# Gate matmuls with high and low weights side by side, changed engine orders, and two more banks in the tail

**Profile.** How to read it: one execution, slowest core, us unless ns; L and a number is a source line. 1 busy time by engine, 2 the same in 40 slices (tenths; PEclk the granted TensorE clock), 3 DMA queues, 4 the chain that set the end, 5 groups by cost and what they waited for, 6 DMA issues and landing times.

```text
span 258.9 us, 4051 instructions
## 1 busy us (share of the span) xinstructions
PE 239.3 (92%) x1143; PEld 152.0 (59%) x1143; DVE 172.6 (67%) x445; ACT 111.7 (43%) x215; POOL 134.9 (52%) x168
## 2 busy tenths in 40 slices
PE   8889999799998697899999998999999999997994
PEld 3336775557566567666678785644444445683772
DVE  0377977987899459978457932367777676225983
ACT  2487433762488563612767122244545444210000
POOL 3069931954164986686789720045677676710000
PEclk9999999999999799999999999999999999999999
DMA  4992990497029110137939955788999982019994
GB/s 122 331 320 78 300 302 14 172 269 130 0 109 218 46 65 22 43 110 128 180 116 161 263 182 91 89 197 167 195 173 162 204 163 74 26 51 302 362 404 181
DMA packets 52100, 42.19 MB, mean 163 GB/s; under 512 B 30318, under 2 KB 42095, under 8 KB 52080
## 3 DMA queue, kind: packets, MB, share of 16 engines
q1 hardware_dynamic: 35824, 26.70, 36.0%
q0 software_dynamic: 9808, 14.95, 25.9%
q10 hardware_dynamic: 6448, 0.29, 2.2%
HBM read 29.14 MB, written 14.88 MB: 170 GB/s over the span
## 4 chain that ended last, share of the span: by engine, by line
PE 27%; POOL 23%; DVE 18%; issue 13%; DMA 11%; ACT 3%; SPq 2%; ACTq 2%; POOLq 1%; DVEq 0%
POOL rows_x L437 10%; POOL pairs_y L504 10%; DMA xt_sb<-x_t_dram 3%; PE bank L1047 3%; PE bank L1023 3%; PE bank L1248 2%; PE bank L1113 2%; DVE negmax L741 2%; DMA w_sb<-pairs_y 2%; PE bank L1114 2%; PE bank L1115 2%; DVE ptl_sb L756 2%; DVE x_sb L841 2%; PE bank L1211 2%; PE bank L1209 2%
## 5 line engine op out<-in xcount | busy, mean ns | idle before, releaser
L504 POOL DMA_INDIRECT pairs_y<-ye_sb,dest_i x39 | 39.3, 1007 | 37.6 <-DVE dest_i L961 27.2
L1248 PE MATMUL bank<-w_sb,xs_sb 128*128 x156 | 40.1, 379 | 1.0 <-DMA xs_sb<-rows_x 1.0
L437 POOL DMA_INDIRECT rows_x<-xs_sb,slot_i x32 | 32.2, 1006 | 15.0 <-issue 8.4
L1113 PE MATMUL bank<-ptl_sb,xth_sb 128*128 128x512 f32 (+1 forms) x72 | 29.1, 404 | 1.6 <-DVE x_sb L841 1.6
L966 DVE TENSOR_TENSOR he_sb<-ge_sb,bank 128x256 bf16<-128x256 f32 x39 | 16.4, 420 | 19.2 <-ACT ge_sb L672 18.3
L672 ACT ACTIVATE ge_sb<-bank 128x256 f32<-128x256 f32 x39 | 14.9, 382 | 30.2 <-PE bank L1248 26.7
L1114 PE MATMUL bank<-pth_sb,xth_sb 128*128 128x512 f32 (+1 forms) x72 | 26.7, 371 | 0.0
L1115 PE MATMUL bank<-pth_sb,xtl_sb 128*128 128x512 f32 (+1 forms) x72 | 26.7, 370 | 0.0
L1264 PE MATMUL bank<-w_sb,het_sb 128*128 x78 | 23.4, 381 | 1.4 <-DVE het_sb L971 1.4
L447 POOL TENSOR_TENSOR xtl_sb<-xt_sb,xth_sb 128x512 fp32r<-128x512 f32 x16 | 20.3, 1285 | 4.4 <-ACT xth_sb L583 4.4
L1248 PEld LDWEIGHTS bank<-w_sb,xs_sb 128*128 128x128 bf16 x156 | 13.7, 98 | 10.9 <-issue 1.9
(11 more groups left out here) (198 smaller groups left out, 548.5 us busy)
## 6 DMA issues: line engine op xcount, KB each, us to landing
x_sb<-x_dram SPq DMA_DIRECT2D x4, 1024.0 KB, 9.6
xt_sb<-x_t_dram SPq DMA_DIRECT2D x4, 1024.0 KB, 5.4
w_sb<-w_t_dram POOLq DMA_DIRECT2D x8, 512.0 KB, 8.7
w_sb<-pairs_y SPq DMA_DIRECT2D x16, 256.0 KB, 5.9
out_dram<-x_sb SPq DMA_DIRECT2D x16, 256.0 KB, 6.4
w_sb<-w_t_dram POOLq DMA_DIRECT2D x8, 256.0 KB, 9.8
rows_x<-wqk_sb SPq DMA_DIRECT2D x8, 136.0 KB, 5.0
ctxb_sb<-ctx_t_dram SPq DMA_DIRECT2D x2, 512.0 KB, 8.0
```

Of the source, the lines that this page charges most:

```text
L437: pool.indirect_dma_start(out=rows_x, out_offset=bass.IndirectOffsetOnAxis(ap=slot_i[:, k, b * T + t:b * T + t + 1], axis=0), in_=rows_sb[ ...
L504: pool.indirect_dma_start(out=pairs_y, out_offset=bass.IndirectOffsetOnAxis(ap=dest_i[:, i:i + 1], axis=0), in_=ye_sb[:, i % YRING, :], in ...
L1113: nc.tensor.matmul(O[t % 2][:, m], xth_sb[:, c, cols], ptl_sb[:, c, m], start=(c == 0), stop=False)
L1248: mm = nc.tensor.matmul(HE[r][:, :], xet_sb[:, i % RING, c, :], w13_sb[:, bass.ds(experts[i], 1), c, :], start=(c == 0), stop=(c == NC - 1))
```

**Timings so far.**

- median of three runs: 259.95 us
- the profiled execution's own time: 260.6 us
- its span in the profile: 258.9 us
- TensorE busy: 239.3 us (92%)
- VectorE busy: 172.6 us (67%)
- GpSimd busy: 134.9 us (52%)
- ScalarE busy: 111.7 us (43%)
- GpSimd's sends of rows (L437), batches 1 to 3: 105.73 to 150.94 us
- first expert matmul (L1248): 158.83 us
- TensorE done with six shared products (L1211): 234.4 us

**Reference program.**

```python
x = x + xattn(layernorm(x), ctx)      # x (4,512,512), ctx (4,512,256)
x = x + moe(layernorm(x))

def xattn(h, ctx):                    # per batch
    q, k = ctx @ Wq.T + bq, ctx @ Wk.T + bk        # width 128
    return h @ softmax(q @ k.T).T                  # (512,512)

def moe(xt):                          # 2048 tokens, 8 experts, top 2, hidden 256
    scores = sigmoid(xt @ gate.T)
    sel = top_k(scores + expert_bias, 2)
    # each chosen token, scaled by its score, bf16, through its expert:
    #   silu(xb @ w1e.T) * (xb @ w3e.T) @ w2e.T
    # shared expert, float32: silu(xt @ sw1.T) * (xt @ sw3.T) @ sw2.T
    return shared + sum of the two chosen experts
```

**Patch.** The gate's high and low weights stand side by side in one array of 16 columns, so that a batch takes eight matmuls instead of twelve; the two halves of the result are summed by the small matmul that also turns it. The exponential now comes behind the turn, so each gate has two ScalarE steps. The addition of epsilon to the variance moves from VectorE to GpSimd. Orders change on GpSimd, ScalarE and VectorE. The tail has eight banks for the shared product instead of six.

```diff
@@ gate, TensorE
-        nc.tensor.matmul(GB[0:E, :], gateh_sb[:, c, :], xnl_sb[b][:, c, :], start=(c == 0), stop=False)
-        nc.tensor.matmul(GB[0:E, :], gateh_sb[:, c, :], xnh_sb[b][:, c, :], start=False, stop=False)
-        mm = nc.tensor.matmul(GB[0:E, :], gatel_sb[:, c, :], xnh_sb[b][:, c, :],
+        nc.tensor.matmul(GB[0:2 * E, :], gatep_sb[:, c, :], xnl_sb[b][:, c, :], start=(c == 0), stop=False)
+        mm = nc.tensor.matmul(GB[0:2 * E, :], gatep_sb[:, c, :], xnh_sb[b][:, c, :],
@@ gate_turn
-        mm = nc.tensor.transpose(GB[:, t * E:(t + 1) * E], zc_sb[0:E, t * P:(t + 1) * P], ident_f[0:E, 0:E])
+        mm = nc.tensor.matmul(GB[:, t * E:(t + 1) * E], zc_sb[0:2 * E, t * P:(t + 1) * P], fold_sb[:, :],
+                              start=True, stop=True)
@@ ScalarE
-    nc.scalar.activation(zc_sb[0:E, :], GB[0:E, :], ACT.Exp, scale=-1.0).then_inc(zt_ready, 1)
+    nc.scalar.activation(zc_sb[0:2 * E, :], GB[0:2 * E, :], ACT.Copy).then_inc(zt_ready, 1)
+
+def gate_exp(b):
+    act.wait_ge(zt_done, b + 1)
+    nc.scalar.activation(expz[:, :, :], GB[:, 0:T * E].rearrange("p (t e) -> p t e", e=E), ACT.Exp,
+                         scale=-1.0).then_inc(zexp_ready, 1)
@@ GpSimd: variance plus epsilon, and row sums tile by tile in batch 0
+    nc.gpsimd.tensor_scalar(var[:, g], stat[:, g, 1], EPS, 1.0, ALU.add, ALU.mult).then_inc(var_made, 1)
+    pool.wait_ge(var_made, b + 1)
...
+        if b == 0:
+            pool.wait_ge(rinv_ready, t + 1)
@@ GpSimd: order around the last batch
+normalise(3)
+rstds(3, stat1, stat1_ready, var1, var1_made, rstd1, rstd1_ready)
+shifts(3)
 send_rows(0, 0, 2)
-normalise(3)
-rstds(3, var1, var1_ready, rstd1, rstd1_ready)
-shifts(3)
-x_lo(3, 0, 2)
-send_rows(0, 2, T)
-x_lo(3, 2, T)
+x_lo(3, 0, 3)
+send_rows(0, 2, 3)
+x_lo(3, 3, T)
+send_rows(0, 3, T)
@@ ScalarE, loop over batches
+    if j == 0:
+        x_hi(0, 0, 2)        # was one call ahead of the loop
...
-    shift_x(j, 0, 2)
+    shift_x(j, 0, 1)
+    if j >= 1:
+        x_out(j - 1, 0, 2)
+    shift_x(j, 1, 2)
...
     if 1 <= j < B - 2:
+        gate_out(j - 1)
+    x_hi(j + 1, 1, T - 1)
+    if 1 <= j < B - 2:
         gate_exp(j - 1)
@@ VectorE
-maxes(0)
+maxes(0, 0, 3)
+sum_of(0)
+maxes(0, 3, T)
+for t in range(1, T):
+    sum_of(t)
...
     if j == 0:
+        x1(0, 0, 1)
         ln1_stats(1, 0, T)
         ln1_end(1)
         gate_parts()
-    x1(j, 0, 1)
     if j >= 1:
         x_out(j - 1, 0, 2)
+        x1(j, 0, 1)
...
-w_lo(0, NC)
 x1(B - 2, 2, 3)
+w_lo(0, 2)
 p_out(B - 1, 0, T)
 x1(B - 2, 3, T)
+w_lo(2, NC)
 top2(B - 3)
...
+shared_gate(0, 1)
 top2(B - 1)
-shared_gate(0, 1)
 positions(B - 1)
@@ banks of the tail
-SY = [bank[4], bank[7], bank[5], bank[6], bank[2], bank[3]]
+SY = [bank[at] for at in (4, 7, 5, 6, 2, 3, 0, 1)]
```

More of the change, by code:

```diff
@@ L81, in build @@
         gate_sb = sb("gate_sb", [P, NC, E])
-        gateh_sb = sb("gateh_sb", [P, NC, E], F32R)
-        gatel_sb = sb("gatel_sb", [P, NC, E], F32R)
+        gatep_sb = sb("gatep_sb", [P, NC, 2 * E], F32R)
+        fold_sb = sb("fold_sb", [2 * E, E])
         bias_sb = sb("bias_sb", [P, E])
@@ L102, in build @@
         mhalf = sb("mhalf", [P, T])
-        eps = sb("eps", [P, T])
         rstd1 = sb("rstd1", [P, G])
@@ L228, in build @@
             sem(n) for n in ("pv_done", "ln1_ready", "xshift_ready", "x1_ready", "xn_ready"))
-        gate_done, zt_done, expz_ready, top_ready = (sem(n) for n in ("gate_done", "zt_done", "expz_ready", "top_ready"))
+        gate_done, zt_done, top_ready = (sem(n) for n in ("gate_done", "zt_done", "top_ready"))
         xs0_pool, xs0_act, xs1_act = sem("xs0_pool"), sem("xs0_act"), sem("xs1_act")
         dve_step = sem("dve_step")
-        var1_ready, rstd1_ready, shift1_made, var2_ready, rstd2_ready = (
-            sem(n) for n in ("var1_ready", "rstd1_ready", "shift1_made", "var2_ready", "rstd2_ready"))
-        zt_ready = sem("zt_ready")
+        stat1_ready, var1_made, rstd1_ready, shift1_made = (
+            sem(n) for n in ("stat1_ready", "var1_made", "rstd1_ready", "shift1_made"))
+        stat2_ready, var2_made, rstd2_ready = (sem(n) for n in ("stat2_ready", "var2_made", "rstd2_ready"))
+        zt_ready, zexp_ready = sem("zt_ready"), sem("zexp_ready")
         rank_done, pos_ready, no_ready, fill_ready, table_ready, dest_ready = (
@@ L363, in _ @@
             nc.gpsimd.memset(mhalf[:, :], -0.5).then_inc(const_made, 1)
-            nc.gpsimd.memset(eps[:, :], EPS).then_inc(const_made, 1)
             nc.gpsimd.memset(chosen[:, :, :], 0.0).then_inc(const_made, 1)
@@ L374, in _ @@
             nc.gpsimd.memset(xs_sb[:, :, :, N:ROW], 0.0).then_inc(const_made, 1)
-            pool.wait_ge(const_made, 12)
+            pool.wait_ge(const_made, 11)
             nc.gpsimd.affine_select(out=ident_f[:, :], in_=ident_f[:, :], compare_op=ALU.not_equal, fill=1.0,
@@ L388, in load_experts, with rstds @@
                     pool.dma_start(w2_sb[:, e, :, :], w2_t[e].rearrange("(c p) n -> p c n", p=P)).then_inc(w_in, 16)
-            def rstds(b, var, var_ready, rstd, ready):
+            def rstds(b, stat, stat_ready, var, var_made, rstd, ready):
                 g = slice(b * T, (b + 1) * T)
-                pool.wait_ge(var_ready, b + 1)
+                pool.wait_ge(stat_ready, b + 1)
+                nc.gpsimd.tensor_scalar(var[:, g], stat[:, g, 1], EPS, 1.0, ALU.add, ALU.mult).then_inc(var_made, 1)
+                pool.wait_ge(var_made, b + 1)
                 nc.gpsimd.tensor_tensor(rstd[:, g], var[:, g], mhalf[:, :], ALU.pow).then_inc(ready, 1)
@@ L403, in normalise @@
             def normalise(b):
-                pool.wait_ge(rinv_ready, b + 1)
+                if b >= 1:
+                    pool.wait_ge(rinv_ready, T + b)
                 for t in range(T):
                     g = b * T + t
+                    if b == 0:
+                        pool.wait_ge(rinv_ready, t + 1)
                     nc.gpsimd.tensor_scalar(p_sb[:, t, :], p_sb[:, t, :], rinv[:, g:g + 1], 1.0,
@@ L451, in _ @@
             x_lo(0, 0, T)
-            rstds(0, var1, var1_ready, rstd1, rstd1_ready)
+            rstds(0, stat1, stat1_ready, var1, var1_made, rstd1, rstd1_ready)
             shifts(0)
@@ L456, in _ @@
             normalise(1)
-            rstds(1, var1, var1_ready, rstd1, rstd1_ready)
+            rstds(1, stat1, stat1_ready, var1, var1_made, rstd1, rstd1_ready)
             shifts(1)
             x_lo(1, 0, T - 1)
-            rstds(0, var2, var2_ready, rstd2, rstd2_ready)
+            rstds(0, stat2, stat2_ready, var2, var2_made, rstd2, rstd2_ready)
             x_lo(1, T - 1, T)
@@ L464, in _ @@
             normalise(2)
-            rstds(2, var1, var1_ready, rstd1, rstd1_ready)
+            rstds(2, stat1, stat1_ready, var1, var1_made, rstd1, rstd1_ready)
             shifts(2)
@@ L468, in _ @@
             scale_rows(0)
-            rstds(1, var2, var2_ready, rstd2, rstd2_ready)
+            rstds(1, stat2, stat2_ready, var2, var2_made, rstd2, rstd2_ready)
             x_lo(2, T - 1, T)
@@ L472, in _ @@
             load_experts(3, 4)
+            normalise(3)
+            rstds(3, stat1, stat1_ready, var1, var1_made, rstd1, rstd1_ready)
+            shifts(3)
             send_rows(0, 0, 2)
-            normalise(3)
-            rstds(3, var1, var1_ready, rstd1, rstd1_ready)
-            shifts(3)
-            x_lo(3, 0, 2)
-            send_rows(0, 2, T)
-            x_lo(3, 2, T)
-            rstds(2, var2, var2_ready, rstd2, rstd2_ready)
+            x_lo(3, 0, 3)
+            send_rows(0, 2, 3)
+            x_lo(3, 3, T)
+            send_rows(0, 3, T)
+            rstds(2, stat2, stat2_ready, var2, var2_made, rstd2, rstd2_ready)
             scale_rows(1)
             send_rows(1)
-            rstds(3, var2, var2_ready, rstd2, rstd2_ready)
+            rstds(3, stat2, stat2_ready, var2, var2_made, rstd2, rstd2_ready)
             pool.wait_ge(swlo_ready, NC)
@@ L544, in x_out, with gate_out @@
                                          ACT.Copy).then_inc(tr_out[t % 2], 1)
-            def gate_exp(b):
+            def gate_out(b):
                 act.wait_ge(gate_done, b + 1)
@@ L558, in scale_rows @@
                 if b == 0:
-                    act.wait_ge(const_made, 12)
+                    act.wait_ge(const_made, 11)
                 for t in range(lo, hi):
@@ L601, in _ @@
             exps(0)
-            x_hi(0, 0, T)
             project_out(1, 0, 1)
@@ L605, in _ @@
                 p_out(j, 0, 2)
+                if j == 0:
+                    x_hi(0, 0, 2)
                 project_out(j + 1, 1 if j == 0 else 0, 2)
                 p_out(j, 2, T)
+                if j == 0:
+                    x_hi(0, 2, T)
                 if j >= 1:
@@ L614, in _ @@
                 if j >= 1:
-                    x_out(j - 1, 0, 2)
+                    x_out(j - 1, 2, T)
                 if j == B - 2:
                     scale_rows(0, 1, 2)
-                if j >= 1:
-                    x_out(j - 1, 2, T)
```

(52 more changed lines are left out.)

**Estimate beforehand.** TensorE is 92% busy, but the experts wait for GpSimd's sends, 105.7 to 150.9 us. Sends some 4 us earlier and 1.4 us in the tail: 260.0 - 4.0 - 1.4 = 254.6 us, range 251.0 to 257.8.

**Outcome.** Faster: a run takes 2.9% less time than it did.

The kernel after takes 252.27 us (median of four runs, 251.86 to 253.48) against 260.02 us before: a ratio of 0.9707, 95% interval 0.9666 to 0.9748, or 7.8 us less. The profiled execution took 251.9 us, with a span of 250.1 us.

The account below looks back on a forecast made before the run.

Parts of the forecast that it names:

- the frame: Whole kernel: work taken off TensorE counts only as far as GpSimd's run of sends begins earlier.
- 1.7 us of clock: TensorE, 87 to 96 us: clock averaging 0.81 behind the wait for scaled probabilities; scaling first removes this 1.7 us loss.
- 0.9 us of gate: Gate of batch 0: about 0.9 us of the 3.7 us from 16 fewer matmuls lies well ahead of the sends.
- 1.4 us of tail: Tail: two more shared products ahead of the gathered rows fill most of the 1.4 us wait; 1.4 us counted.
- what reaches the sends: Ahead of GpSimd's sends: the sends, and so the experts, come some 4 us earlier.
- nearly without a pause: GpSimd, 105.7 to 150.9 us: token rows are sent almost continuously, and the experts' first matmul waits for the last.
- The sums taken by tile: TensorE's wait for scaled probabilities: row sums taken tile by tile save the other 1.1 us of it.
- something that swallows gains: Around the last batch's scaling: VectorE, busy for 24.2 of 27 us, swallows part of the gain.
- the cost of the moved weight splits: VectorE: two weight splits, now ahead of the last-but-one top-2, cost 1.4 us.
- the extra step: Each gate: a second ScalarE step counts 0.5 us against the gain.

**Why the prediction was right, and where it was not.**

I forecast 254.6 us, from 251.0 to 257.8; 252.3 us came. The direction and the frame held, while one large term was missing and others were wrong. That the total came so close is partly luck: 1.7 us of clock, 0.9 us of gate and 1.4 us of tail, 4.0 us in all, stood in my sum and are not borne out, and an early lead that I had left out more than made up for them.

**The main cause is the order of work on GpSimd, ScalarE and VectorE, in two parts that give more together than apart.** One part is a swap on GpSimd: the last batch's probabilities are scaled ahead of four sends of batch 0. The other lies earlier: the row sums of batch 0 taken tile by tile, its first result added sooner, and the turned tiles of the second norm split ahead of the next result. Both parts put on the kernel before, with the old gate and tail, took 253.35 us against 260.60 (ratio 0.9737, 0.9667 to 0.9807), 7.3 of the 7.8 us. The swap alone took 257.03 us against 259.69 (2.7 us less). All of the change without the swap took 259.16 us against 259.69, no difference that can be told (0.9891 to 1.0012). In its trace TensorE reached the probabilities 5.7 us earlier and waited 3.9 us for them instead of 2.2 us, since GpSimd scaled them only behind the four sends. Within the early part the single orders were not run apart.

**Right: the frame.** I said that TensorE's savings count only as far as GpSimd's run of sends starts earlier. That run started 7.3 us earlier (105.7 to 98.5 us), and the first expert matmul 6.9 us earlier (157.4 to 150.5 us), beside 7.8 us of time. I had called the run nearly without a pause, which it isn't: in both kernels GpSimd waits 2.0 us in it for the top 2 of batch 2. So not only the gate of batch 0 but also those of batches 1 and 2 lie ahead of sends that wait for them; still the sends of batch 2 follow those of batch 1 by 19.4 us before and 19.8 us after.

**Right in kind, too small: what reaches the sends.** I had some 4 us. The sums taken by tile gave 1.3 us of lead by the first attention matmul (I had 1.1). Missing from my sum were two waits of TensorE, 1.3 and 1.1 us, for normalised tiles that VectorE splits into high and low parts; the reordered splits left 0.2 us in front of the turned tiles, though 0.9 us of the first came back ahead of batch 0's gate. The lead at the second pair of batch 1's turned tiles was 4.0 us before the swap acted at all. I treated VectorE, busy for 24.2 of 27 us, as something that swallows gains; in the traces it was the order of its outputs that moved those waits.

**Wrong: that the clock loss of 1.7 us goes away with the swap.** It didn't. The clock averages 0.81 from 87 to 96 us before and after. The old wait of 2.2 us is gone, but ScalarE now writes four scaled tiles ahead of copying batch 1's gate result, and TensorE waits 1.8 us for that copy; the half clock follows that wait instead. With the copy moved ahead of the four tiles the clock stayed at 1.00 from 87 to 97 us and the kernel took 250.84 us, a ratio of 0.9641 (0.9599 to 0.9682) against 0.9707 (0.9666 to 0.9748). With the swap alone the dip was not gone either: it came behind a wait of 2.1 us for the top 2 of batch 1, with a clock of 0.51 from 102 to 105 us.

The Trainium skill (TensorE: Matmul & The Clock Gate, "What's actually happening") names two clock states, 1.2 GHz for an idle array and 2.4 GHz for a busy one. The trace agrees on the two levels: in the kernel after, the clock from 92 to 95 us is 0.50, the lower one, and matmuls of 256 columns start 0.21 us apart there instead of 0.12 us.

**Wrong in effect: the gate.** I let about 0.9 us of its saved 3.7 us count (16 matmuls, 0.23 us from start to start; with the 0.24 us that I named it would be 3.8 us). With the old gate put back and all else kept, the kernel took 251.11 us (ratio 0.9660, 0.9608 to 0.9712), no slower than with the new one. Each gate saves 0.92 us, but its turn (the small product that puts tokens on partitions) takes 0.98 us as a float32 product instead of 0.34 us as a transpose, and TensorE asks for ScalarE's result 0.92 us sooner than with twelve matmuls.

The Trainium skill (TensorE: Matmul & The Clock Gate, "Terms") says that trn2's transpose mode is four times faster for float32. The trace agrees in direction: 0.98 against 0.34 us, a factor of 2.9, though the two turns also differ in size (16 partitions against 8).

**Not borne out: 1.4 us from the two more banks in the tail.** The wait for gathered rows did shrink, from 1.4 to 0.4 us, and the lead grew from 7.7 to 9.4 us there in the traced executions. But with six banks put back the median was 252.16 us, as with eight. One execution of that kernel, the traced one, waited 1.7 us and took 254.4 us; the others took 251.9 to 252.4 us. Whether the banks help only in some executions is open.

**Not seen: the cost of the moved weight splits.** I charged 1.4 us for two of VectorE's weight splits, now ahead of what I called the last-but-one top 2. It is that of batch 1, and all four splits stood ahead of it before too; two of them moved to just in front of it. In the trace VectorE was done with them and then idled 0.9 us until ScalarE's exponential came. What held the top 2 back was the late gate copy: with it moved forward, the sends of batch 1 started 1.4 us earlier. That is a cause that I had priced at 0.5 us for the extra step alone, and not for its place in ScalarE's list.

**What to carry to other kernels.**

When several engines hold each other back in turn, a single change can show nothing: here one swap gave 2.7 us, all the rest nothing that could be told without it, and the swap with the early orders 7.3 us. Before crediting a saving, find the first point behind it where its engine waits for another, and ask what that other engine has queued ahead. A matmul saved is worth what is left after the operations that replace it. An extra step on a second engine can cost more by its place in that engine's list than by its duration: here the gate's copy took 0.6 us, and TensorE waited 1.8 us for it.

**What the runs showed of the hardware.**

I had not expected how closely the half clock goes with single waits in the middle of a kernel. Waits of TensorE of 2.2 us (the kernel before), 3.9 and 1.8 us (all of the change but the swap), 2.1 us (the swap alone) and 1.8 us (the kernel after, and again with six banks) were each followed by a stretch at half clock. In the profiled executions of three kernels whose longest wait there was 1.4 us (the old gate put back), 1.6 us (the swap with the early orders) and 1.3 us (the gate copy first) the clock stayed at 1.00 from 87 to 112 us. The length of a single wait isn't all of it: with six banks in the tail four waits of at most 0.7 us, 1.7 us together, from 226 to 231 us were followed by half clock from 230.9 to 234.9 us.

In the middle of the kernel the dip comes later than the wait. In the kernel before TensorE idles from 84.0 to 86.2 us, and the clock is 1.00 until 87 us and 0.50 from 88 to 90 us (length, TensorE busy, clock, DMA share, GB/s):

```profile
87.00:88.00 1.00, 1.00 (x6) 0.59 0.00 0
88.00:89.00 1.00, 1.00 (x7) 0.50 0.00 0
89.00:90.00 1.00, 1.00 (x5) 0.50 0.05 16
```

So its price falls on matmuls that had nothing to do with the wait.
